# Bringing the inverse softmax sums of 14 head pairs to rows by DMA, and weighing one iteration later

## Chip, cores and metric

The kernel is one program on all 8 NeuronCores of a Trainium2 chip. Each core works on 2 of the 16 batch rows, and no data passes between cores. The metric is the device time in microseconds of the slowest core.

## What is computed

Four sublayers follow each other, each on a layer norm of x that a condition vector scales and shifts, and each added to x through a gate: a gated scan over time, a masked feed-forward, a causal attention with 16 heads of 64 and rotary positions, and a low-rank GELU block. The change lies in the attention, on x of 16 x 256 x 128 in float32:

```python
q = (x @ wq.T), k = (x @ wk.T), v = (x @ wv.T)      # 16 heads of 64
q, k = rotary(q), rotary(k)
scores = q @ k.T * 64**-0.5, -inf above the diagonal
probs = softmax(scores)
out = concat_heads(probs @ v) @ wo.T
```

The softmax is divided out late: the kernel forms exp(scores - max) and its row sums, multiplies the unnormalised probabilities with v, and scales the result by the inverse sum.

## The kernel before

**Units.** Attention on a core is 16 units (`UNITS`): 2 batch rows times 8 pairs of heads. A unit u has the heads 2u and 2u + 1. There are 256 queries and keys, in two tiles of 128 (`NT`), so a head has three 128x128 blocks of probabilities below and on the diagonal.

**Stages of a unit.** `project` (TensorE, L1028) makes q and k of the pair, 512 columns in one PSUM bank. VectorE rotates them with a shuffle (`rotate_swap`, L457) and a product with the cosines (`rotate_cos`, L460), and GpSimd multiplies the shuffled half with the sines (L620) and adds (L629) into `qk`. `scores` (L1044) is 8 matmuls. `row_max` on VectorE (L476, L478, twice a unit) masks and finds the negated maximum. `exps` on ScalarE (L759, L761) makes `probs` and the sums `rsum`, four per partition for a unit. `turn` (L1056) transposes the six blocks of `probs` into the banks 4 and 5, `turned_to_sbuf` (L752, ScalarE) copies each bank to `turned`, and `weigh` (L1076) is 8 matmuls of `val` with `turned`, into the first half of bank 6. The result has the head's 64 dimensions on the partitions (both heads give 128) and the 256 queries along the columns. `scale_heads` (L505, VectorE) multiplies it with the inverse sums into `oT`, and `project_out` (L1102) adds its product with the output weight in bank 7.

**The inverse sums.** `rsum` has the queries on the partitions. `scale_heads` wants them along the columns, the same in all 64 partitions of a head. So `invert` takes the reciprocal (L487), spreads the four values of each partition over 256 columns with a shuffle (`inv_wide`, L489), and `turn` ends with two more transposes (L1061) that bring it to the last 128 columns of the banks 4 and 5. The copy of a bank to `turned` is therefore 512 columns wide, three blocks of probabilities and one of inverses.

**Order of the work.** Each engine has its instructions in an order written out by hand, and semaphores hold them. TensorE's loop over u (up to `UNITS - 2`) is the one that sets the order:

```python
for u in range(UNITS - 2):
    turn(u)
    project(u + AHEAD)      # AHEAD = 4, while there is one
    scores(u + 2)
    weigh(u)
    fill_slot(u)            # a piece of v for later units, or other work, in the second half of bank 6
    project_out(u - 1)
```

VectorE's loop over u is: `scale_heads(u - 1)`, `rotate_swap` and `rotate_cos` of u + 4, `row_max(2u + 4)`, `invert(u + 1)`, `row_max(2u + 5)`. ScalarE's is: `slot_out(u - 1)` (L773, copies the piece of v), `exps(2u + 2)`, `turned_to_sbuf(u)` twice, `exps(2u + 3)`. Semaphore waits that matter here: `scores(u)` waits for `exps(2u - 2)`, since it overwrites that head's bank. `weigh(u)` waits for the copies `turned_out` of its unit and for `scale_heads(u - 1)`, which reads the same half of bank 6. `turned_to_sbuf(u)` waits for `scale_heads(u - 2)`, the last reader of the buffer.

**End of the loop.** In the last iterations VectorE also normalises row 0 for the GELU block (`find_stats`, `normalise` at L324, `modulate` at L332), and TensorE transposes it (`to_d_major`, L845). The last two units come after the loop, with a few steps in another order.

**SyncE.** Its queue issues the loads of inputs and weights at the start, then nothing until it stores x (L293).

Of the kernel before, what the change touches and what calls it, by code (L numbers as in the profile page):

```python
# [6 lines left out]
ALU = mybir.AluOpType  # L7
# [33 lines left out]
SCAN_Y = (4, 3)  # L41
DOWN_Y = (6, 5)
AHEAD = 4
QK_DEPTH = 4
SCORE_BANKS = (2, 1, 3)
TURN_BANKS = (4, 5)
# [8 lines left out]
def program(nc, a, out):  # L55
    ctx = ExitStack()
    with ctx:
# [86 lines left out]
        nmax = sb("nmax", [P, 4, NT])  # L144
        rsum = sb("rsum", [P, 4, NT])
        inv = sb("inv", [P, 2, 2, NT])
        inv_wide = sb("inv_wide", [P, 2, NT, 2 * DH])
        probs = sb("probs", [P, 4, 3 * P])
        turned = sb("turned", [P, 4, 4 * P])
# [19 lines left out]
        s_woT = sem("attention_output_weight_loaded")  # L169
        s_rank_w = sem("low_rank_weights_loaded")  # L170
        s_out = sem("output_stored")


        filler_set = sem("filler_set")
# [90 lines left out]
        @block.sync  # L265
        def _(sp):
            def load_modulation(n):
                sp.dma_start(wmod[:, n // 2, n % 2 * 3 * D:(n % 2 + 1) * 3 * D],
                             a["wmod"][:, n // 2, n % 2 * 3 * D:(n % 2 + 1) * 3 * D]).then_inc(s_mod[n], 16)

            sp.dma_start(row_tiles(0), a["x"][:, 0:NT, :]).then_inc(s_x[0], 16)
            load_modulation(SCAN)
            sp.dma_start(row_tiles(1), a["x"][:, NT:2 * NT, :]).then_inc(s_x[1], 16)
            for dst, name in ((m1T, "m1T"), (m2, "m2")):
                sp.dma_start(dst[0:DH, :], a[name]).then_inc(s_m12, 16)
            sp.wait_ge(cleared, 1)
# [25 lines left out]
        def _(dve):  # L302
# [178 lines left out]
            def invert(u):  # L481

                dve.wait_ge(exp_done, 2 * u + 2)
                if u >= 2:
                    dve.wait_ge(turned_ps, 2 * (u - 2) + 2)
                heads = slice(2 * u % 4, 2 * u % 4 + 2)
                dve.reciprocal(inv[:, u % 2, :, :], rsum[:, heads, :]).then_inc(inverted, 1)  # L487
                dve.wait_ge(inverted, u + 1)
                dve.stream_shuffle(inv_wide[:, u % 2, :, :].rearrange("p j (h d) -> p j h d", h=2),  # L489
                                   inv[:, u % 2, :, :].rearrange("p h j -> p j h").unsqueeze(3).to_broadcast([P, NT, 2, DH]),  # L490
                                   IN_PLACE).then_inc(inv_done, 1)

            def scale_heads(u):

                t, p = u // PAIRS, u % PAIRS
                dve.wait_ge(oT_ps, u + 1)
                if u == TURN_SLOT:
                    dve.wait_ge(each["h"][1], nth("h", ATTEND))
                if u in V_SLOTS:
                    row, _, _ = slot_chunk(u)  # L500
                    dve.wait_ge(L[ATTEND]["v"][row], V_SLOTS.index(u) + 3 if row == 0 else V_SLOTS.index(u) - 3)
# [3 lines left out]
                dve.tensor_tensor(oT[:, u % 2, :].rearrange("p (j t) -> p j t", j=NT),  # L505
                                  weigh_bank(u)[:, 0:T].rearrange("p (j t) -> p j t", j=NT),
                                  turned[:, heads, 3 * P:4 * P], ALU.mult).then_inc(oT_out, 1)

            dve.wait_ge(s_attn_c, 32)
            rotate_swap(0)  # L510
# [20 lines left out]
               .then_inc(negated, 1)  # L531
            find_gate(ATTEND)
            for u in range(UNITS - 1):
                if u >= 1:
                    scale_heads(u - 1)
                if u == PAIRS + 1:
                    apply_gate(ATTEND, 0, bank[OUT_BANK][:, 0:T])
                if u + AHEAD < UNITS:
                    rotate_swap(u + AHEAD)
# [7 lines left out]
                    row_max(2 * u + 5)  # L547
                if u == 6:
                    find_gate(GELU)
                if u == UNITS - 5:  # L550
                    dve.wait_ge(each["x"][0], nth("x", ATTEND))
                    find_stats(GELU, 0)
                    find_moments(GELU, 0)
                if u == UNITS - 4:
                    normalise(GELU, 0)
                if u == UNITS - 3:
                    modulate(GELU, 0, bank[0][:, 0:T])
            scale_heads(UNITS - 2)
            scale_heads(UNITS - 1)

# [116 lines left out]
        def _(act):  # L677
# [68 lines left out]
            def turned_to_sbuf(u, side):  # L746
# [68 lines left out]
        def _(pe):  # L815
# [231 lines left out]
            def turn(u):  # L1047
# [3 lines left out]
                for side in range(2):  # L1051
                    h = 2 * u + side
                    pe.wait_ge(exp_done, h + 1)
                    for blk in range(3):
                        cols = slice(blk * P, (blk + 1) * P)
                        pe.transpose(turn_bank(u, side)[:, cols], probs[:, h % 4, cols], ident[:, :])  # L1056
                if u == UNITS - 1:
                    weigh(u - 1)
                pe.wait_ge(inv_done, u + 1)
                for j in range(NT):  # L1060
                    pe.transpose(turn_bank(u, j)[:, 3 * P:4 * P], inv_wide[:, u % 2, j, :], ident[:, :])\  # L1061
                      .then_inc(turned_ps, 1)

            def weigh(u):
                t, p = u // PAIRS, u % PAIRS
                pe.wait_ge(L[ATTEND]["v"][t], values_needed(u))
                if 1 <= u < UNITS - 1:
                    pe.wait_ge(oT_out, u)
                if u - 1 in V_SLOTS:
                    row, _, _ = slot_chunk(u - 1)  # L1070
                    pe.wait_ge(L[ATTEND]["v"][row], V_SLOTS.index(u - 1) + (3 if row == 0 else -3))
# [62 lines left out]
            for u in range(UNITS - 2):  # L1134
# [93 lines left out]
```

## Time and profile before

| | |
|---|---|
| median of 3 runs | 128.64 us (128.59 to 128.97) |
| the profiled execution | 129.64 us |
| its span, first to last instruction of the slowest core | 127.8 us (cores: 125.0 to 127.8) |
| granted TensorE clock | 1.000 (0.999 on core 1) |
| PE busy | 118.2 us, 93% |
| PEld busy | 86.2 us, 67% |
| DVE busy | 87.1 us, 68% |
| ACT busy | 70.1 us, 55% |
| POOL busy | 60.3 us, 47% |
| DMA | 5.28 MB, nearly all in the first 25 us |

PE is TensorE's matmuls, PEld its weight loads, DVE is VectorE, ACT ScalarE, POOL GpSimd, SPq the queue of SyncE. Busy shares are means over stages with different limits, so they name a candidate and no more; the chain of waits, followed back from the last instruction, says in each stretch what the next step waited for. Attention's steady stretch runs from about 57 to 102 us.

### The profile page before, as it was taken

To read this page: it belongs to the slowest core of one execution; us is meant where nothing else is said; L and a number is where in the kernel's file an instruction comes from. 1 tells how busy PE (TensorE), PEld (TensorE's weight loads), DVE (VectorE), ACT (ScalarE), POOL (GpSimd) and SP (SyncE) were. 2 spreads that over 40 slices of the span, in tenths; PEclk is the share of its full clock that TensorE was granted. 3 is DMA by queue.
4 is the path that set the end of the run, shared out by engine and by line. 5 is a ranking of instruction groups with operands and counts; after the bars stand their busy time and mean duration, and the time that the engine had idled before them with its cause. 6 is when DMAs were issued, how large, how long until landed. Compare 5 with 4: busy or idle time off the path is not lost.

```text
span 127.8 us, 2512 instructions; the slowest of 8 cores (125.0 to 127.8 us)
## 1 busy us (share of the span) xinstructions
PE 118.2 (93%) x772; PEld 86.2 (67%) x772; DVE 87.1 (68%) x348; ACT 70.1 (55%) x218; POOL 60.3 (47%) x64
## 2 busy tenths in 40 slices
PE   5989979999999988799999999999999997969991
PEld 1545746876585855576886787688678765748991
DVE  6545668655779779986787669869766983914411
ACT  3122570373126626757855865685586576954450
POOL 4243170202434919968597867487588750000200
PEclk9999999999999999999999999999999999999999
DMA  3588997000000000000000000000000000000011
GB/s 77 109 209 249 283 294 297 12 0 0 0 0 0 0 0 5 3 0 3 0 3 5 0 0 0 5 0 3 3 0 5 0 0 0 0 0 5 0 44 41
DMA packets 3459, 5.28 MB, mean 41 GB/s; under 512 B 979, under 2 KB 2389, under 8 KB 3446
## 3 DMA queue, kind: packets, MB, share of 16 engines
q1 hardware_dynamic: 2948, 4.99, 13.3%
q0 software_dynamic: 64, 0.13, 0.6%
q8 instruction: 6, 0.10, 0.4%
q10 hardware_dynamic: 434, 0.00, 0.2%
q14 instruction: 7, 0.06, 0.1%
HBM read 4.86 MB, written 0.26 MB: 40 GB/s over the span
## 4 chain that ended last, share of the span: by engine, by line
PE 78%; DVE 7%; DMA 5%; ACT 4%; issue 3%; SPq 1%; POOL 1%; DVEq 0%; ACTq 0%
PE bank L1028 10%; PE bank L1076 10%; PE bank L1044 9%; PE bank L1014 7%; PE bank L1056 7%; PE bank L1102 6%; DMA x<-in_x_dram 5%; PE bank L883 3%; PE bank L888 3%; PE bank L1007 3%; PE bank L917 3%; PE bank L994 3%; PE bank L1061 3%; ACT turned L752 2%; PE bank L879 2%
## 5 line engine op out<-in xcount | busy, mean ns | idle before, releaser
L620 POOL TENSOR_TENSOR rope_b<-rope_s,rope_tab 128x512 f32<-128x512 f32 x16 | 20.4, 1273 | 18.4 <-DVE rope_s L457 16.6
L584 POOL TENSOR_TENSOR rstd<-var_eps,minus_half 128x2 f32<-128x2 f32 x8 | 5.9, 740 | 32.6 <-DVE var_eps L317 32.5
L629 POOL TENSOR_TENSOR qk<-rope_a,rope_b 128x512 f32<-128x512 f32 x15 | 19.1, 1276 | 1.2
L752 ACT ACTIVATE turned<-bank 128x512 f32<-128x512 f32 x32 | 17.4, 596 | 2.7 <-PE bank L1061 2.5
L1028 PE MATMUL bank<-hT,w_attn 128*128 128x256 f32 x64 | 16.7, 383 | 1.1 <-DVE rope_a L460 1.1
L1076 PE MATMUL bank<-turned,val 128*64 128x256 f32 (+1 forms) x128 | 13.9, 338 | 1.6 <-ACT turned L752 1.6
L761 ACT ACTIVATE probs<-bank,nmax 128x256 f32<-128x256 f32 x32 | 15.4, 481 | 0.0
L1044 PE MATMUL bank<-qk 64*128 64x128 f32 (+1 forms) x128 | 14.8, 350 | 0.1
L478 DVE CUSTOM_DVE_ANT_0 bank<-bank,causal 128x256 f32<-128x256 f32 x32 | 14.8, 464 | 0.0
L1076 PEld LDWEIGHTS bank<-turned,val 128*64 128x64 f32 x128 | 8.0, 136 | 8.9 <-issue 6.7
L759 ACT ACTIVATE probs<-bank,nmax 128x128 f32<-128x128 f32 x32 | 11.8, 370 | 3.8 <-DVE nmax L478 3.8
L1056 PE MATMUL bank<-ident,probs 128*128 128x128 f32 x96 | 13.2, 273 | 0.0
L1028 PEld LDWEIGHTS bank<-hT,w_attn 128*128 128x128 f32 x64 | 11.0, 190 | 2.5 <-DVE rope_s L457 1.3
L773 ACT ACTIVATE val<-bank 128x256 f32<-128x256 f32 x12 | 4.6, 383 | 14.5 <-PE bank L1014 14.5
L1044 PEld LDWEIGHTS bank<-qk 64*128 64x128 f32 x128 | 8.4, 186 | 5.5 <-issue 4.1
L457 DVE STREAM_SHUFFLE rope_s<-bank 128x512 f32<-128x512 f32 x16 | 11.7, 729 | 0.0
L476 DVE CUSTOM_DVE_ANT_0 bank<-bank,causal 128x128 f32<-128x128 f32 x32 | 9.4, 294 | 2.9 <-PE bank L1044 2.9
L1056 PEld LDWEIGHTS bank<-ident,probs 128*128 128x128 f32 x96 | 11.0, 141 | 0.4 <-issue 0.3
L460 DVE TENSOR_TENSOR rope_a<-bank,rope_tab 128x512 f32<-128x512 f32 x16 | 10.8, 675 | 0.0
L1014 PE MATMUL bank<-w_attn,hT 128*128 128x256 f32 (+1 forms) x28 | 10.5, 458 | 0.0
L505 DVE TENSOR_TENSOR oT<-bank,turned 128x256 f32<-128x256 f32 x16 | 6.7, 419 | 3.7 <-PE bank L1076 3.7
L457 DVE LOAD_MASK_SELECT rope_s<-bank x16 | 0.2, 14 | 11.8 <-PE bank L1028 11.7
(117 smaller groups left out, 228.5 us busy)
## 6 DMA issues: line engine op xcount, KB each, us to landing
w_attn<-in_w_attn_dram SPq DMA_DIRECT2D x3, 512.0 KB, 8.2
wmod<-in_wmod_dram SPq DMA_DIRECT2D x4, 192.0 KB, 7.1
w<-in_w_dram SPq DMA_DIRECT2D x2, 256.0 KB, 6.7
rope_tab<-in_rope_dram SPq DMA_DIRECT2D x1, 512.0 KB, 9.0
woT<-in_woT_dram SPq DMA_DIRECT2D x1, 512.0 KB, 11.3
x<-in_x_dram SPq DMA_DIRECT2D x2, 128.0 KB, 4.4
out_dram<-x SPq DMA_DIRECT2D x2, 128.0 KB, 1.7
m<-in_m_dram SPq DMA_DIRECT2D x1, 128.0 KB, 7.6
```

The source lines that it names most:

```text
L457: dve.stream_shuffle(rope_s[:, u % 2, :], project_bank(u)[:, :], SWAP).then_inc(swapped, 1)
L478: dve.tensor_tensor_reduce(s[:, P:3 * P], s[:, P:3 * P], causal[:, :], -1.0, FAR, ALU.add, ALU.min, nmax[:, h % 4, 1:2]).then_inc(nmax_don ...
L620: pool.tensor_tensor(rope_b[:, u % 2, :], rope_s[:, u % 2, :], rope_tab[:, 2:4, :].rearrange("p a t -> p (a t)"), ALU.mult)\
L629: pool.tensor_tensor(qk[:, u % QK_DEPTH, :], rope_a[:, u % 2, :], rope_b[:, u % 2, :], ALU.add)\
L752: act.activation(turned[:, h % 4, :], turn_bank(u, side)[:, :], ACT.Copy).then_inc(turned_out, 1)
L759: act.activation(probs[:, h % 4, 0:P], s[:, 0:P], ACT.Exp, bias=nmax[:, h % 4, 0:1], scale=-1.0, accum_out=rsum[:, h % 4, 0:1])
L761: act.activation(probs[:, h % 4, P:3 * P], s[:, P:3 * P], ACT.Exp, bias=nmax[:, h % 4, 1:2], scale=-1.0, accum_out=rsum[:, h % 4, 1:2]).th ...
L1014: return pe.matmul(psum, hT[:, r, tok], w_attn[:, 2, cols], start=True, stop=True)
L1028: last = pe.matmul(project_bank(u)[:, i * T:(i + 1) * T], w_attn[:, i, cols], hT[:, r, :], start=True, stop=True)
L1044: last = pe.matmul(score_bank(h)[:, at], pair[:, queries], pair[:, keys], start=True, stop=True)
L1056: pe.transpose(turn_bank(u, side)[:, cols], probs[:, h % 4, cols], ident[:, :])
L1076: last = pe.matmul(weigh_bank(u)[side, kt * P:T], val[:, t, kt, head * DH:(head + 1) * DH], turned[:, h % 4, 2 * kt * P:(2 + kt) * P], sta ...
```

## The change

`SPREAD_BY_DMA = 14`. For the units 0 to 13, `inv_wide` and its two transposes go. `invert` stops after the reciprocal. SyncE's queue waits for it, stores the 128x4 inverses to a small DRAM tensor so that each head's 256 values lie in one row there (single 4-byte elements), waits until they have landed, and issues two loads, one per head, that each read a row of 1 KB into 64 partitions of `inv_rows`. `scale_heads` reads `inv_rows` in place of `turned`, and ScalarE copies 384 columns of a bank in place of 512. To give the transfers time, `weigh` and `project_out` of a unit come one iteration later, and so do `scale_heads` and the last steps of row 0 (`find_stats`, `normalise`, `modulate`, `to_d_major`). The units 14 and 15 keep the shuffle and the transposes.

```diff
@@ block.sync
+            for u in range(SPREAD_BY_DMA):
+                sp.wait_ge(inverted, u + 1)
+                if u >= 2:
+                    sp.wait_ge(s_inv_rows[u % 2], 16 * 2 * (u // 2))
+                sp.dma_start(inv_row[u % 2].ap().rearrange("h j p -> p h j"), inv[:, u % 2, :, :],
+                             allow_slow_non_contiguous=True).then_inc(s_inv_row, 16)
+                sp.wait_ge(s_inv_row, 16 * (u + 1))
+                if u >= 2:
+                    sp.wait_ge(oT_out, u - 1)
+                for h in range(2):
+                    sp.dma_start(inv_rows[h * DH:(h + 1) * DH, u % 2, :],
+                                 inv_row[u % 2].ap().rearrange("h j p -> h (j p)")[h:h + 1, :].to_broadcast([DH, T]))\
+                      .then_inc(s_inv_rows[u % 2], 16)
@@ invert (VectorE)
                 if u >= 2:
+                    dve.wait_ge(s_inv_row, 16 * min(u - 1, SPREAD_BY_DMA))
+                if u >= SPREAD_BY_DMA + 2:
                     dve.wait_ge(turned_ps, 2 * (u - 2) + 2)
...
-                dve.wait_ge(inverted, u + 1)
-                dve.stream_shuffle(inv_wide[:, u % 2, :, :]...
+                if u >= SPREAD_BY_DMA:
+                    dve.wait_ge(inverted, u + 1)
+                    dve.stream_shuffle(inv_wide[:, u % 2, :, :]...
@@ scale_heads (VectorE)
+                if u < SPREAD_BY_DMA:
+                    dve.wait_ge(s_inv_rows[u % 2], 16 * 2 * (u // 2 + 1))
+                    inverse = inv_rows[:, u % 2, :].rearrange("p (j t) -> p j t", j=NT)
+                else:
+                    inverse = turned[:, heads, 3 * P:4 * P]
@@ VectorE's loop
-                if u >= 1:
-                    scale_heads(u - 1)
+                if u >= 2:
+                    scale_heads(u - 2)
...
-                if u == UNITS - 5:
+                if u == UNITS - 4:
                     dve.wait_ge(each["x"][0], nth("x", ATTEND))
                     find_stats(GELU, 0)
                     find_moments(GELU, 0)
-                if u == UNITS - 4:
+                if u == UNITS - 3:
                     normalise(GELU, 0)
-                if u == UNITS - 3:
+                if u == UNITS - 2:
                     modulate(GELU, 0, bank[0][:, 0:T])
@@ turned_to_sbuf (ScalarE)
-                    act.wait_ge(oT_out, u - 1)
-                act.activation(turned[:, h % 4, :], turn_bank(u, side)[:, :], ACT.Copy).then_inc(turned_out, 1)
+                    act.wait_ge(oT_ps, u - 1)
+                cols = slice(0, (3 if u < SPREAD_BY_DMA else 4) * P)
+                act.activation(turned[:, h % 4, cols], turn_bank(u, side)[:, cols], ACT.Copy).then_inc(turned_out, 1)
@@ turn (TensorE)
-                if u == UNITS - 1:
+                if u >= SPREAD_BY_DMA:
                     weigh(u - 1)
-                pe.wait_ge(inv_done, u + 1)
-                for j in range(NT):
-                    pe.transpose(turn_bank(u, j)[:, 3 * P:4 * P], inv_wide[:, u % 2, j, :], ident[:, :])\
-                      .then_inc(turned_ps, 1)
+                    pe.wait_ge(inv_done, u - SPREAD_BY_DMA + 1)
+                    for j in range(NT):
+                        pe.transpose(turn_bank(u, j)[:, 3 * P:4 * P], inv_wide[:, u % 2, j, :], ident[:, :])\
+                          .then_inc(turned_ps, 1)
@@ TensorE's loop
-                weigh(u)
+                if u >= 1:
+                    weigh(u - 1)
                 fill_slot(u)
-                if u >= 1:
-                    project_out(u - 1)
-                if u == UNITS - 4:
+                if u >= 2:
+                    project_out(u - 2)
+                if u == UNITS - 3:
                     to_d_major(GELU, 0, halves(bank[0]))
             turn(UNITS - 2)
-            project_out(UNITS - 3)
+            project_out(UNITS - 4)
             pe.wait_ge(each["h"][0], nth("h", GELU))
             turn(UNITS - 1)
+            project_out(UNITS - 3)
             weigh(UNITS - 1)
```

The instructions of one iteration of TensorE's loop, before. The rows are line, operation, output <- inputs, shape; `probs` are the six blocks, `inv_wide` the inverses, `turned,val` is `weigh`, `w_attn,hT` the piece of v, `woT,oT` is `project_out`:

```order
L1056 MATMUL bank<-ident,probs 128x128 x6
L1061 MATMUL bank<-ident,inv_wide 128x128 x2
L1028 MATMUL bank<-hT,w_attn 128x256 x2
L1044 MATMUL bank<-qk 128x128 x2
L1044 MATMUL bank<-qk 128x256 x2
L1076 MATMUL bank<-turned,val 64x256 x2
L1076 MATMUL bank<-turned,val 64x128 x2
L1014 MATMUL bank<-w_attn,hT 128x256
L1102 MATMUL bank<-woT,oT 128x128 x2
```

The L1061 row leaves this iteration. The others stay in this order (their lines become L1083, L1055, L1071, L1105, L1041, L1131), with `weigh` and `project_out` now of a unit one lower.

TensorE from the last piece of v to the last product of the output weight, before:

```order
L1014 MATMUL bank<-w_attn,hT 128x256
L1102 MATMUL bank<-woT_gated,oT 128x128 x2
L845 MATMUL bank<-ident,xn 128x128 x2
L1056 MATMUL bank<-ident,probs 128x128 x6
L1061 MATMUL bank<-ident,inv_wide 128x128 x2
L1044 MATMUL bank<-qk 128x128 x2
L1044 MATMUL bank<-qk 128x256 x2
L1076 MATMUL bank<-turned,val 64x256 x2
L1076 MATMUL bank<-turned,val 64x128 x2
L1102 MATMUL bank<-woT_gated,oT 128x128 x2
L1056 MATMUL bank<-ident,probs 128x128 x6
```

And now, in the same place, from the scores of unit 15 on:

```order
L1071 MATMUL bank<-qk 128x256 x2
L1105 MATMUL bank<-turned,val 64x256 x2
L1105 MATMUL bank<-turned,val 64x128 x2
L1131 MATMUL bank<-woT_gated,oT 128x128 x2
L872 MATMUL bank<-ident,xn 128x128 x2
L1083 MATMUL bank<-ident,probs 128x128 x6
L1105 MATMUL bank<-turned,val 64x256 x2
L1105 MATMUL bank<-turned,val 64x128 x2
L1090 MATMUL bank<-ident,inv_wide 128x128 x2
L1131 MATMUL bank<-woT_gated,oT 128x128 x2
L1083 MATMUL bank<-ident,probs 128x128 x6
```

The transposes of row 0 (`xn`) moved from ahead of unit 13's `turn` and `scores(15)` to behind them, right ahead of unit 14's `turn`; and `weigh(13)` stands between unit 14's blocks and its inverses.

SyncE's queue after its last load of a weight, for each of the 14 units:

```order
L300 DMA inverse_row<-inv 128x4x1
L306 DMA inv_rows<-inverse_row 64x256 x2
```

Before, the queue had nothing between the load of `woT` and the two stores of x.

## Rows read from the trace of the kernel before

**Rows 1.** The page, part 1: busy time of the engines.
```profile
PE 118.2 (93%) x772; PEld 86.2 (67%) x772; DVE 87.1 (68%) x348; ACT 70.1 (55%) x218; POOL 60.3 (47%) x64
```

**Rows 2.** Chain that ended last, one iteration: start us, us, what.
```profile
65.57 0.45 PE bank L1102 x4
66.02 0.66 PE bank L1056 x6
66.67 0.22 PE bank L1061 x2
66.89 0.86 PE bank L1028 x4
67.75 0.86 PE bank L1044 x8
68.61 0.80 PE bank L1076 x8
69.41 0.63 PE bank L1014 x2
```

**Rows 3.** Timeline of DVE, same iteration: start us, us, engine, line, operation, idle before.
```profile
65.14 0.17 DVE L487 RECIPROCAL inv<-rsum 128x4 f32<-128x4 f32 x1
65.34 0.44 DVE L489 STREAM_SHUFFLE inv_wide<-inv 128x256 f32<-128x256 f32 x1
...
66.27 0.43 DVE L505 TENSOR_TENSOR oT<-bank,turned 128x256 f32<-128x256 f32 x1
67.80 0.01 DVE L457 LOAD_MASK_SELECT rope_s<-bank  x1 [1.10 <-PE bank L1028]
```

**Rows 4.** Timeline of ACT, same iteration.
```profile
66.82 1.08 ACT L752 ACTIVATE turned<-bank 128x512 f32<-128x512 f32 x2
...
70.08 0.39 ACT L773 ACTIVATE val<-bank 128x256 f32<-128x256 f32 x1 [1.37 <-PE bank L1014]
```

**Rows 5.** The chain again, start of the loop.
```profile
51.52 0.57 DVE rope_a L460
...
53.74 0.87 PE bank L1028 x4
54.60 0.86 PE bank L1044 x8
...
57.34 0.66 PE bank L1056 x6
```

**Rows 6.** Timeline of ACT, start of the loop: exps of head 4.
```profile
52.93 0.35 ACT L759 ACTIVATE probs<-bank,nmax 128x128 f32<-128x128 f32 x1
...
53.63 0.20 ACT L761 ACTIVATION_READ_ACCUMULATOR probs<-bank,nmax 128x1 f32 x1
```

**Rows 7.** The chain again, end of the loop.
```profile
101.33 0.45 PE bank L1102 x4
...
102.70 0.36 issue
...
105.89 0.35 DVE xn L324
...
106.29 0.44 PE bank L845 x2
...
115.77 1.23 PE bank L1102 x8
```

**Rows 8.** DMA issues: names, queue, count, KB, us from issue to landing.
```profile
out_dram<-x SPq DMA_DIRECT2D x2, 128.0 KB, 1.7
cT<-in_cT_dram ACTq DMA_DIRECT2D x1, 2.0 KB, 2.8
wg<-in_wg_dram ACTq DMA_DIRECT2D x1, 0.5 KB, 3.8
bg<-in_bg_dram ACTq DMA_DIRECT2D x1, 0.5 KB, 6.5
```

**Rows 9.** The stores of x: time that the queue needs to issue one.
```profile
L293 SPq DMA_DIRECT2D out_dram<-x x2: 344/346/348, 122.1 to 125.7; - x2
```

More of the change, by code:

```diff
@@ L43 @@
 AHEAD = 4
+SPREAD_BY_DMA = 14
 QK_DEPTH = 4
@@ L146, in program @@
         inv = sb("inv", [P, 2, 2, NT])
+        inv_rows = sb("inv_rows", [P, 2, T])
+        inv_row = [nc.dram_tensor(f"inverse_row_{i}", [2, NT, P], F32) for i in range(2)]
         inv_wide = sb("inv_wide", [P, 2, NT, 2 * DH])
@@ L171, in program @@
         s_out = sem("output_stored")
+        s_inv_row = sem("inverse_rows_stored")
+        s_inv_rows = [sem(f"inverse_rows_loaded_{i}") for i in range(2)]
         filler_set = sem("filler_set")
@@ L487, in invert @@
                 dve.reciprocal(inv[:, u % 2, :, :], rsum[:, heads, :]).then_inc(inverted, 1)
-                dve.wait_ge(inverted, u + 1)
-                dve.stream_shuffle(inv_wide[:, u % 2, :, :].rearrange("p j (h d) -> p j h d", h=2),
-                                   inv[:, u % 2, :, :].rearrange("p h j -> p j h").unsqueeze(3).to_broadcast([P, NT, 2, DH]),
-                                   IN_PLACE).then_inc(inv_done, 1)
+                if u >= SPREAD_BY_DMA:
+                    dve.wait_ge(inverted, u + 1)
+                    dve.stream_shuffle(inv_wide[:, u % 2, :, :].rearrange("p j (h d) -> p j h d", h=2),
+                                       inv[:, u % 2, :, :].rearrange("p h j -> p j h").unsqueeze(3)
+                                       .to_broadcast([P, NT, 2, DH]), IN_PLACE).then_inc(inv_done, 1)
             def scale_heads(u):
-                t, p = u // PAIRS, u % PAIRS
                 dve.wait_ge(oT_ps, u + 1)
-                if u == TURN_SLOT:
+                if u + 1 == TURN_SLOT:
                     dve.wait_ge(each["h"][1], nth("h", ATTEND))
-                if u in V_SLOTS:
-                    row, _, _ = slot_chunk(u)
-                    dve.wait_ge(L[ATTEND]["v"][row], V_SLOTS.index(u) + 3 if row == 0 else V_SLOTS.index(u) - 3)
+                if u + 1 in V_SLOTS:
+                    row, _, _ = slot_chunk(u + 1)
+                    dve.wait_ge(L[ATTEND]["v"][row], V_SLOTS.index(u + 1) + 3 if row == 0 else V_SLOTS.index(u + 1) - 3)
                 if u >= 2:
@@ L504, in scale_heads @@
                 heads = slice(2 * u % 4, 2 * u % 4 + 2)
+                if u < SPREAD_BY_DMA:
[3 more added lines that the diff above has]
+                    inverse = turned[:, heads, 3 * P:4 * P]
                 dve.tensor_tensor(oT[:, u % 2, :].rearrange("p (j t) -> p j t", j=NT),
                                   weigh_bank(u)[:, 0:T].rearrange("p (j t) -> p j t", j=NT),
-                                  turned[:, heads, 3 * P:4 * P], ALU.mult).then_inc(oT_out, 1)
+                                  inverse, ALU.mult).then_inc(oT_out, 1)
             dve.wait_ge(s_attn_c, 32)
@@ L533, in _ @@
             for u in range(UNITS - 1):
-                if u >= 1:
-                    scale_heads(u - 1)
-                if u == PAIRS + 1:
+                if u >= 2:
+                    scale_heads(u - 2)
+                if u == PAIRS + 2:
                     apply_gate(ATTEND, 0, bank[OUT_BANK][:, 0:T])
@@ L553, in _ @@
                     find_moments(GELU, 0)
-                if u == UNITS - 4:
+                if u == UNITS - 3:
                     normalise(GELU, 0)
-                if u == UNITS - 3:
+                if u == UNITS - 2:
                     modulate(GELU, 0, bank[0][:, 0:T])
+            scale_heads(UNITS - 3)
             scale_heads(UNITS - 2)
@@ L1055, in turn @@
                         cols = slice(blk * P, (blk + 1) * P)
-                        pe.transpose(turn_bank(u, side)[:, cols], probs[:, h % 4, cols], ident[:, :])
-                if u == UNITS - 1:
+                        last = pe.transpose(turn_bank(u, side)[:, cols], probs[:, h % 4, cols], ident[:, :])
+                    if u < SPREAD_BY_DMA:
+                        last.then_inc(turned_ps, 1)
+                if u >= SPREAD_BY_DMA:
                     weigh(u - 1)
-                pe.wait_ge(inv_done, u + 1)
-                for j in range(NT):
-                    pe.transpose(turn_bank(u, j)[:, 3 * P:4 * P], inv_wide[:, u % 2, j, :], ident[:, :])\
-                      .then_inc(turned_ps, 1)
+                    pe.wait_ge(inv_done, u - SPREAD_BY_DMA + 1)
+                    for j in range(NT):
+                        pe.transpose(turn_bank(u, j)[:, 3 * P:4 * P], inv_wide[:, u % 2, j, :], ident[:, :])\
+                          .then_inc(turned_ps, 1)
             def weigh(u):
@@ L1068, in weigh @@
                     pe.wait_ge(oT_out, u)
-                if u - 1 in V_SLOTS:
-                    row, _, _ = slot_chunk(u - 1)
-                    pe.wait_ge(L[ATTEND]["v"][row], V_SLOTS.index(u - 1) + (3 if row == 0 else -3))
+                if u in V_SLOTS:
+                    row, _, _ = slot_chunk(u)
+                    pe.wait_ge(L[ATTEND]["v"][row], V_SLOTS.index(u) + (3 if row == 0 else -3))
                 pe.wait_ge(turned_out, 2 * u + 2)
```

## Prediction
> **What bounds the kernel now.** I read the page first: PE is busy 93% of the span, DVE 68%, ACT 55% [rows 1]. That names TensorE as a candidate only. The chain of waits decides. In one iteration of the steady loop [rows 2] every step is PE: `project_out` 0.45 us, six transposes 0.66, the two transposes of the inverses 0.22, `project` 0.86, `scores` 0.86, `weigh` 0.80, the piece of v 0.63, together 4.48 us. The reader is to see that nothing but PE stands in it: TensorE never waits, and the period of a unit is the sum of its matmuls. The same iteration on the others shows their room: DVE sat idle 1.10 us before its shuffle, held by PE [rows 3], and ACT 1.37 us before it copied v, also held by PE [rows 4]. So work taken from PE shortens the loop, and work taken from DVE or ACT does not, until their idle time is used up. At both ends of the loop it is different: there the chain runs through DVE and ACT [rows 5, 7].
>
> **The change part by part.**
>
> *TensorE, steady loop.* An iteration loses the two transposes of the inverses, 0.22 us in the chain [rows 2]. The period falls from 4.48 to about 4.26 us. For the units 2 to 11, whose iterations are all PE, that is 10 x 0.22 = 2.2 us.
>
> *TensorE, start of the loop.* Before, `project` of unit 5 began at 53.74 [rows 5], behind the transposes of unit 1's inverses, which had waited for DVE's shuffle. Now it waits only for `rotate_cos`, which ends at 51.52 + 0.57 = 52.09. `scores(3)` then waits for `exps` of head 4, which end at 53.63 + 0.20 = 53.83 [rows 6]; I take 53.95, against 54.60 before [rows 5]. Next come `weigh(0)` 0.80 and v 0.63, but no `project_out`, which came one iteration later. Unit 2's `turn` starts at 53.95 + 0.86 + 0.80 + 0.63 = 56.24 in place of 57.34 [rows 5]: 1.1 us earlier. In this the two removals of the units 0 and 1 are contained, and so is what is late next, the exponentials.
>
> *TensorE, end of the loop.* I count from the end of the last piece of v but one, 101.33 [rows 7]; from there to the end of the last `project_out`, 115.77 + 1.23 = 117.00, it is 15.67 us now. In the new order: `scores(14)` still start 1.37 later (102.70 [rows 7]), since they wait for ACT and not for the transposes. After them `weigh` and v end at 3.67. ACT copies v (0.3) and does `exps(28)` (0.9, [rows 6] from first to last), so `scores(15)` run from 5.05 to 5.92. DVE's two `row_max` end at about 7.15 (0.55 to 0.6 each, by the room between the shuffle and the scaling in [rows 3]), the reciprocal and the shuffle of unit 14 at 7.75 (0.54), and only then `normalise` of row 0 at 8.3 (two of 0.35 less their overlap, [rows 7]), because it was moved behind `invert(14)`. PE has nothing to do from 7.2 to 8.35. Then in series: transposes of row 0 0.44, `turn(14)` 0.66, `weigh(13)` 0.85, inverses 0.25, two copies of 512 columns 1.08 [rows 4] and a hop of 0.15, `weigh(14)` 0.85, inverses 0.25, two copies and a hop 1.25, `weigh(15)` 0.87, two `project_out` 1.23. It ends at 16.25: 0.6 us longer than now.
>
> *DVE* loses 14 shuffles of 0.44 us [rows 3]. *ACT* copies 384 columns in place of 512, 28 times. Both I cost at nothing: their idle time of 1.10 and 1.37 us an iteration hides them, and it grows by 0.1 to 0.2 us here. Were PE's cover gone, a copy's time would count, as it does in the last two units, which the change leaves at 512 columns.
>
> *The transfers.* For each unit SyncE's queue now issues three. Behind it waits nothing until the stores of x at the end, so the stores of x are not held. Who waits for the rows is `scale_heads`, with all of DVE's later work behind it, and then `weigh` of the next unit. The inverse is ready at 65.14 + 0.17 = 65.31; the scaling after it comes at 66.27 [rows 3], and the unit's own comes two iterations behind that, at 66.27 - 0.34 + 2 x 4.26 = 74.45. That leaves 9.1 us. Call T the time of the store from issue to landing. A load of 64 KB I take at 1.7 us, as the store of 128 KB took [rows 8], and an issue at 0.35 [rows 9]. The round trip is T + 0.2 (two hops) + 0.35 + 1.7 = T + 2.25. The queue itself works unit by unit, and is taken for T + 0.2 + 2 x 0.35 + 0.1, about T + 1.0.
>
> No row shows T: no store of 4-byte pieces is in the trace. From below it is bounded by the store of x, 1.7 us; from above by the load of `bg`, 6.5 us, 128 pieces of 4 bytes issued while the DMA engines were full. Between lie `cT`, 2.8, and `wg`, 3.8 [rows 8]. I take 2.8: `cT` has the same 128 x 4 values and went out first, ahead of the crowd, and here the DMA engines are idle. Then the queue is taken for 3.8 us of 4.26, and the rows arrive after 5.05 us of the 9.1. It costs nothing.
>
> *Sum.* 1.1 + 2.2 - 0.6 = 2.7 us less. The profiled execution took 129.64 us and would take 126.9; its median is 1.0 lower than that, 128.64, so **125.9 us**.
>
> What speaks against T = 2.8 is the pattern. The row of `cT` is of 16 contiguous bytes a partition on both sides; this store writes 512 single elements. The Trainium skill (DMA: Bandwidth & Descriptors, Rules for kernel authors) says that a non-contiguous last dimension becomes one descriptor per element, and its Specifications that below 512 B the DMA does a read-modify-write. By the row the sum is 125.9 us; by that rule T is more, and what it would make of the time is the first rival.
>
> **The rivals.**
>
> *1. The store is slow, and SyncE's queue sets the pace (slower, 0.20).* Mechanism: the queue waits for each store before it issues the loads, and takes the next unit only then. If T + 1.0 exceeds 4.26, each of some 13 units adds T - 3.26 of lateness; the first 9.1 - (T + 2.25) us are absorbed, and the rest holds `scale_heads` and with it PE. The loss is 14 T - 49.2 us: zero at T = 3.5, and equal to the gain of 2.7 at T = 3.7, from where the change is slower. At `wg`'s 3.8 it is 4.0, so 128.64 - 2.7 + 4.0 = 129.9 us; at 4.5 it is 13.8, so 140 us; at `bg`'s 6.5, 168 us. For it: four times as many pieces as any of the small rows have. Against it: `wg` and `bg` shared the engines with megabytes of weights, and these stores share them with nothing.
>
> *2. The ends take back more than I count (faster by less, 0.13).* Then the start gives 0.3 rather than 1.1 (if another late step of DVE or ACT holds unit 1's iteration, as `exps` does), or the end costs 1.2 rather than 0.6. The time would be 127.3 us. For it: the chain at the ends already runs through three engines, and each moved step can be late there. Against it: the steady part, 2.2 us, does not depend on it.
>
> *3. The store lies just at the limit (no change, 0.05).* T between 3.5 and 3.7: 126 to 128.6 us, and I count it with the unchanged.
>
> **How the numbers follow.** 0.62 for the forecast, 0.13, 0.05 and 0.20 for the rivals. A measurement of this kernel can tell about 0.3%, 0.4 us, from no change. Faster by more than that: 0.62 and 0.10 of rival 2, so 0.72. Within it: 0.03 of rival 2 and rival 3, so 0.08. Slower: 0.20. The forecast's own range is 124.8 (the end costs nothing and ACT lets unit 1 go earlier) to 127; the range for 8 in 10 reaches up through the rivals 2 and 3 to 129.2, and leaves out most of rival 1.
>
> **What would show it.** In the profile after: no L1090 rows (`inv_wide` transposes) except four at the end; the chain all PE in the middle with a period near 4.26 us; DVE's idle time before its shuffle still ended by PE; a store's landing near 2.8 us and the queue of SyncE waiting mostly for DVE's reciprocal; and at the end PE idle for about 1 us, released by `xn`, ahead of unit 14. I am wrong if `oT` waits for a DMA in the steady loop, if SyncE waits mostly for its own store, or if the period stays above 4.4 us with PE waiting for ACT or DVE.

## The result and the profile after

The changed kernel takes 313.77 us (311.05 to 319.05, 4 runs), the kernel before 128.68 us: a ratio of 2.430 (95% interval 2.414 to 2.447). The chip has a slower state, in which a whole program takes some per cent longer; every ratio here leaves out the runs in it, one of these four among them (319.05). The forecast was 125.9 us with a range up to 129.2. It was wrong by far, and on the side of its first rival.

The page of the changed kernel, parts 1 and 2; it answers to [rows 1].

```profile
PE 143.4 (46%) x744; PEld 103.7 (33%) x744; DVE 84.5 (27%) x320; ACT 68.9 (22%) x218; POOL 60.0 (19%) x64
...
PE   7799997273060804307170700833330603221396
...
PEclk9999999957586775956875675689575765555579
```

PE fell from 93% of the span to 46%, and no other engine took its place. From the eighth of the 40 slices on, PE works in short bursts. The clock that PE was granted fell too, in many slices to 5 or 6 tenths; 0.50 is its lower level of 1.2 GHz.

The chain of waits of the changed kernel, over four units of the steady loop. It stands where [rows 2] stood, which were PE and nothing else.

```profile
63.31 16.42 DMA inverse_row<-inv
79.73 0.02 issue
79.75 0.45 SPq L306
...
80.23 0.60 SPq L306
...
80.95 16.85 DMA inverse_row<-inv
...
97.81 0.44 SPq L306
...
98.30 0.59 SPq L306
...
98.98 17.56 DMA inverse_row<-inv
...
117.74 13.55 DMA inverse_row<-inv
```

The whole chain is one loop on SyncE's queue: store, wait for it, issue two loads, next store. From 98.98 to 117.74 it takes 18.76 us for one unit, of which the store is 17.56; over all 14 units a store took from 10.16 to 22.02 us. PE's forecast period of 4.26 us is nowhere in it.

Who waited for whom on SyncE's queue of the changed kernel: us in total, times, longest.

```profile
SPq L306 <- DMA inverse_row<-inv: 221.1, 14, 21.4
SPq L300 <- DVE inv L507: 28.8, 1, 28.8
```

Its DMA issues: count, KB, us from issue to landing.

```profile
inv_rows<-inverse_row SPq DMA_DIRECT2D x28, 64.0 KB, 4.1
```

A load took 4.1 us in the median, where the prediction assumed 1.7. DVE and PE in its timeline, for one unit:

```profile
101.01 0.42 DVE L530 TENSOR_TENSOR oT<-bank,inv_rows 128x256 f32<-128x256 f32 x1 [2.25 <-DMA inv_rows<-inverse_row]
...
101.54 1.55 PE L1105 MATMUL bank<-turned,val 128*64 128x256 f32 x8 [10.32 <-issue]
...
116.64 0.18 DVE L507 RECIPROCAL inv<-rsum 128x4 f32<-128x4 f32 x1 [13.33 <-DMA inverse_row<-inv]
```

All 14 stores were waited for, 221.1 / 14 = 15.8 us each, to which 0.54 us of issue come: T = 16.3 us where the prediction took 2.8. The queue waited for the reciprocal only once, for the first unit. DVE met the lateness in two places: at the scaling, which waits for the rows, and at the reciprocal, which waits until the store of two units before has landed, so that its buffer is free. `weigh` on PE then came after 10.32 us without a matmul. Its eight matmuls took 1.55 us, against 0.87 in the timeline of before, for the clock was granted at 0.50 from 98 to 102 us. The row of before:

```profile
68.54 0.87 PE L1076 MATMUL bank<-turned,val 128*64 128x256 f32 x8
```

The size agrees with the rival's mechanism: 14 units x (16.3 + 1.2 - 4.26) = 185 us, and 313.77 - 128.68 = 185.1. That is closer than it deserves, since the absorbed lateness and the gain on PE are left out on one side and the slower clock on the other.

**Where in the store the time lies.** Busy time by stretch, for the store issued at 117.74 that landed at 131.28. Columns: stretch, its length, PE, PEld, DVE, ACT and POOL busy, clock, share of the DMA engines, GB/s.

```profile
120.00:121.00 1.00, 0.00 (x0) 0.00 (x0) 0.16 (x1) 0.00 (x0) 0.00 (x0) 0.50 0.45 51
121.00:125.00 4.00, 3.63 (x16) 2.83 (x17) 2.13 (x8) 0.90 (x4) 2.53 (x2) 0.50 0.00 0
125.00:131.00 6.00, 3.00 (x18) 2.22 (x16) 0.00 (x0) 1.27 (x4) 0.00 (x0) 0.90 0.00 0
```

By 121 us the DMA engines had nothing left to move. For the last 10 us they stand at a share of 0.00, and still the store was not reported as landed. So these 10 us are not the moving of 512 pieces by the DMA engines, but something after it. The Trainium skill (DMA: Bandwidth & Descriptors, Anatomy of one DMA), where it takes apart a DMA issued by GpSimd, says that the semaphore can fire only when the last byte is confirmed in the target memory. This store is SyncE's, and its trace fits the same account, with 10 us between the last DMA activity and the landing.

### The profile page after: what moved, and what is told of

Same layout as the page of the kernel before. It is cut to its first block, busy times and chain, and to the rows that moved or that the text cites. A ratio compares the mean times of both kernels' runs of the same rounds, so it can differ in the third digit from the quotient of the medians.

```text
span 312.5 us, 2503 instructions; the slowest of 8 cores (306.5 to 312.5 us)
## 1 busy us (share of the span) xinstructions
PE 143.4 (46%) x744; PEld 103.7 (33%) x744; DVE 84.5 (27%) x320; ACT 68.9 (22%) x218; POOL 60.0 (19%) x64
## 4 chain that ended last, share of the span: by engine, by line
DMA 76%; PE 12%; SPq 5%; issue 2%; DVE 2%; ACT 1%; POOL 0%; DVEq 0%
DMA inverse_row<-inv 73%; SPq L306 5%; DMA m<-in_m_dram 3%; PE bank L910 1%; PE bank L915 1%; PE bank L1034 1%; PE bank L1021 1%; PE bank L1105 1%; PE bank L1055 1%; PE bank L906 1%; PE bank L944 1%; PE bank L1083 0%; DVE hid L403 0%; PE bank L1131 0%; PE bank L901 0%
## 5 line engine op out<-in xcount | busy, mean ns | idle before, releaser
L1105 PE MATMUL bank<-turned,val 128*64 128x256 f32 (+1 forms) x128 | 24.0, 524 | 139.9 <-issue 139.7
L1105 PEld LDWEIGHTS bank<-turned,val 128*64 128x64 f32 x128 | 13.3, 211 | 151.0 <-issue 150.6
L507 DVE RECIPROCAL inv<-rsum 128x4 f32<-128x4 f32 x16 | 2.8, 177 | 114.0 <-DMA inverse_row<-inv 113.4
L530 DVE TENSOR_TENSOR oT<-bank,inv_rows 128x256 f32<-128x256 f32 x14 | 5.9, 424 | 81.9 <-DMA inv_rows<-inverse_row 81.9
L1083 PE MATMUL bank<-ident,probs 128*128 128x128 f32 x96 | 19.2, 357 | 9.2 <-DVE hT L350 9.2
L779 ACT ACTIVATE turned<-bank 128x384 f32<-128x384 f32 (+1 forms) x32 | 15.1, 504 | 36.7 <-PE bank L1090 33.7
L1083 PEld LDWEIGHTS bank<-ident,probs 128*128 128x128 f32 x96 | 17.0, 196 | 10.0 <-DVE hT L350 9.5
L1055 PE MATMUL bank<-hT,w_attn 128*128 128x256 f32 x64 | 18.1, 407 | 1.9 <-DVE rope_a L478 1.9
L1071 PE MATMUL bank<-qk 64*128 64x128 f32 (+1 forms) x128 | 15.7, 365 | 6.5 <-ACT probs L788 6.4
L1041 PE MATMUL bank<-w_attn,hT 128*128 128x256 f32 (+1 forms) x28 | 15.8, 660 | 0.0
L496 DVE CUSTOM_DVE_ANT_0 bank<-bank,causal 128x256 f32<-128x256 f32 x32 | 14.9, 464 | 0.0
L1055 PEld LDWEIGHTS bank<-hT,w_attn 128*128 128x128 f32 x64 | 12.3, 213 | 3.7 <-DVE rope_s L475 2.3
L1071 PEld LDWEIGHTS bank<-qk 64*128 64x128 f32 x128 | 9.0, 197 | 12.4 <-issue 11.6
```

The costliest lines, as they stand in the source:

```text
L496: dve.tensor_tensor_reduce(s[:, P:3 * P], s[:, P:3 * P], causal[:, :], -1.0, FAR, ALU.add, ALU.min, nmax[:, h % 4, 1:2]).then_inc(nmax_don ...
L779: act.activation(turned[:, h % 4, cols], turn_bank(u, side)[:, cols], ACT.Copy).then_inc(turned_out, 1)
L1041: return pe.matmul(psum, hT[:, r, tok], w_attn[:, 2, cols], start=True, stop=True)
L1055: last = pe.matmul(project_bank(u)[:, i * T:(i + 1) * T], w_attn[:, i, cols], hT[:, r, :], start=True, stop=True)
L1071: last = pe.matmul(score_bank(h)[:, at], pair[:, queries], pair[:, keys], start=True, stop=True)
L1083: last = pe.transpose(turn_bank(u, side)[:, cols], probs[:, h % 4, cols], ident[:, :])
```

## The experiments

Three theories of the store stood against each other. **P**: each piece costs time, wherever it goes. **D**: each small write to DRAM costs time. **L**: small writes that lie close together in DRAM wait for each other. In the changed kernel the 512 values of a unit lie side by side in 2 KB, so 64 bytes have 16 writers. Writers to 64 bytes are used below as the measure of how densely the pieces lie; the 64 bytes are a guess at the size of the stretch that they share, and e7_space8 and e8_space64 come back to it. Waits are given for the slowest core, and their range over all eight in the table at the end.

### e1_pieces16: 128 pieces of 16 bytes

```diff
-        inv_row = [nc.dram_tensor(f"inverse_row_{i}", [2, NT, P], F32) for i in range(2)]
+        inv_row = [nc.dram_tensor(f"inverse_row_{i}", [P, 2 * NT], F32) for i in range(2)]
...
-                sp.dma_start(inv_row[u % 2].ap().rearrange("h j p -> p h j"), inv[:, u % 2, :, :],
+                sp.dma_start(inv_row[u % 2].ap(), inv[:, u % 2, :, :].rearrange("p h j -> p (h j)"))
```

> The store of the inverses keeps its 2 KB and its place in DRAM, but goes out as 128 contiguous pieces of 16 bytes, in the order they have on the partitions (the loads read the same 2 KB, so the values land in the wrong columns: this kernel leaves out the reordering of the inverses). Theory P, the time goes with the number of pieces: the store takes about a quarter of the 15.8 us that the queue waited on average, 4 to 6 us, and the kernel 150 to 180 us. Theory L, 4-byte writes that fall into the same line of DRAM wait for each other: 4 writers a 64-byte line in place of 16, so also about a quarter, 4 to 6 us. Theory D, every single-element write to DRAM is slow by itself: a quarter of the writes, 4 to 6 us. If the store stays at 15 us, it is none of them, but the DRAM round trip of a store that others read.

145.87 us; the store landed after 4.1 us, and the queue waited 47.1 / 14 = 3.4 us for it:

```profile
SPq L305 <- DMA inverse_row<-inv: 47.1, 14, 5.2
...
inverse_row<-inv SPq DMA_DIRECT2D x14, 2.0 KB, 4.1
```

All three theories had foretold a quarter of the wait, 4 to 6 us, and 150 to 180 us for the kernel; both came out a little lower. It shows that the data's way through DRAM and back is not at fault, and no more.

### e2_apart: the same 512 pieces, 512 bytes apart

```diff
+        inv_row = [nc.dram_tensor(f"inverse_row_{i}", [2, NT, P, P], F32) for i in range(2)]
...
+                sp.dma_start(inv_row[u % 2].ap()[:, :, :, 0].rearrange("h j p -> p h j"), inv[:, u % 2, :, :],
...
+                                 a["rope"][h:h + 1, 0, :].to_broadcast([DH, T]))
```

> 512 pieces of 4 bytes as in the changed kernel, but each goes to a place of its own, 512 bytes from the next; the two loads read a row of the rotary table in DRAM (this kernel leaves out the use of the inverses). Theory L (shared lines): the store falls to 2 to 4 us and the kernel to 125 to 140 us. Theory P (number of pieces) and theory D (each small write to DRAM): the store stays near 15.8 us, the kernel near 314 us.

127.76 us, under the kernel before beside it (128.77). The same number of pieces, of the same size, to the same memory. Their places differ, and so does the source of the two loads, which e3_quarter below shares. Whom the queue waited for:

```profile
SPq L300 <- DVE inv L507: 41.6, 9, 30.9
SPq L311 <- DVE x L593: 18.1, 2, 14.9
SPq L306 <- DMA inverse_row<-inv: 15.9, 13, 2.1
```

The landing of its stores, among the DMA issues:

```profile
inverse_row<-inv SPq DMA_DIRECT2D x14, 2.0 KB, 2.3
```

The wait fell from 221.1 to 15.9 us in total, and a store landed after 2.3 us. P and D had foretold no change, and neither can be the main cost; L stands.

### e3_quarter: 128 pieces of 4 bytes, side by side

```diff
+                sp.dma_start(inv_row[u % 2].ap()[0:1, 0:1, :].rearrange("h j p -> p (h j)"), inv[:, u % 2, 0, 0:1],
```

> Only one of the four columns is stored, 128 pieces of 4 bytes to 512 adjacent bytes, so 16 writers a 64-byte line as in the changed kernel, but on 8 lines and not 32; the loads read a row of the rotary table (this kernel leaves out the use of the inverses and three quarters of the store). Theory P and theory D: a quarter, 4 to 6 us, kernel 150 to 180 us. Theory L, if a line is served alone and lines beside each other: the store stays near 15 us, kernel near 310 us; if lines share one queue, it cannot be told from P here.

267.34 us. The queue waited 176.1 / 14 = 12.6 us a store:

```profile
SPq L306 <- DMA inverse_row<-inv: 176.1, 14, 19.7
```

A quarter of the pieces and of the bytes, and four fifths of the wait on the slowest core. It has as many pieces as e1_pieces16, which waited 3.4 us, and the same loads as e2_apart, so the number of pieces alone does not make it slow, and the source of the loads does not either. What the long waits have in common is how densely the pieces lie: 16 writers to 64 bytes in this kernel and in the changed one, 4 in e1_pieces16. L, with stretches of 64 bytes served beside each other, had foretold a wait near 15 us and 310 us for the kernel, so it is not the whole account. The cores also differ widely: here the wait is 8.0 to 12.6 us and the span 205.4 to 265.5 us, while in the changed kernel the wait is 14.9 to 15.9 on every core. With the same density, fewer pieces do wait less.

### e4_sbuf: 512 pieces of 4 bytes into SBUF

```diff
+        inv_row = [sb(f"inv_row_{i}", [P, 2, NT, 2]) for i in range(2)]
...
+                sp.dma_start(inv_row[u % 2][:, :, :, 0], inv[:, u % 2, :, :],
```

> 512 pieces of 4 bytes again, but written into SBUF (every second element of a tile of 128 partitions) in place of DRAM; the loads read a row of the rotary table (this kernel leaves out the use of the inverses). Theory P (pieces cost the DMA engines their time, wherever they go): the store stays near 15.8 us, kernel near 314 us. Theories D and L (the time lies in DRAM): the store takes 2 to 3 us, SyncE's queue is free again in under 4.3 us, and the kernel takes 125 to 128 us.

126.20 us; a store landed after 2.0 us. So P falls a second time.

```profile
inv_row<-inv SPq DMA_DIRECT2D x14, 2.0 KB, 2.0
```

This kernel is also the changed one with its store made cheap and its loads from another tensor, and shows what the prediction's other terms were worth. Its chain in the steady loop:

```profile
72.13 0.66 PE bank L1083 x6
72.78 0.87 PE bank L1055 x4
73.65 0.86 PE bank L1071 x8
74.50 0.80 PE bank L1105 x8
75.30 0.63 PE bank L1041 x2
```

It is all PE again, and L1055, `project`, comes every 4.25 us (72.78 and 77.03 in the chain).

### e5_shift_only: no transfer, but the later order

```diff
-SPREAD_BY_DMA = 14
+SPREAD_BY_DMA = 0
+LATE = 14
...
-                if u >= SPREAD_BY_DMA:
+                if u >= LATE:
                     weigh(u - 1)
...
-                    act.wait_ge(oT_ps, u - 1)
+                    act.wait_ge(oT_out, u - 1)
```

> No transfers at all: every unit keeps its shuffle, its two transposes of the inverses and the copy of 512 columns, and only the weighing and what follows it come one iteration later. By the prediction's working the later order gives about 0.9 us at the start of the loop (1.1 less one removal of 0.22) and takes 0.6 us or more at its end, so 128 to 129 us, no change within 0.5 us. If the shift itself were at fault for the time of the changed kernel, it would be far above 129 us.

129.56 us (10 runs), a ratio to the kernel before of 1.0053 (1.0028 to 1.0079). So the order alone costs about 0.7 us, a little more than expected, and has no part in the 185 us. The start of the loop gave less without the removal: from unit 0's first transpose to unit 2's it took 55.31 - 44.85 = 10.46 us, against 10.90 before. The end took more: from the scores of unit 14 to the end of the last `project_out` 116.25 - 100.84 = 15.41 us, against 14.30 before. PE in the timeline of this kernel (core 1), at its end:

```profile
106.22 0.71 PE L1131 MATMUL bank<-woT_gated,oT 128*128 128x128 f32 x4
108.34 0.44 PE L873 MATMUL bank<-ident,xn 128*128 128x128 f32 x2 [1.40 <-DVE xn L343]
```

The wait is the one that the prediction named: `normalise`, moved behind `invert(14)`.

### e6_blocks: a store whose pieces share no 64 bytes, in a whole kernel

VectorE turns the four columns of inverses in blocks of 32 x 32, so that 32 neighbouring queries of one head and tile lie in one partition, and the store has pieces of 128 bytes.

```diff
+                if u < SPREAD_BY_DMA:
+                    dve.wait_ge(inverted, u + 1)
+                    dve.transpose(inv_turned[:, u % 2, :], inv32[:, u % 2, :]).then_inc(inv_in_rows, 1)
...
+        inv_row = [nc.dram_tensor(f"inverse_row_{i}", [32, 4, 32], F32) for i in range(2)]
...
-                sp.wait_ge(inverted, u + 1)
+                sp.wait_ge(inv_in_rows, u + 1)
...
+                sp.dma_start(inv_row[u % 2].ap().rearrange("c b r -> b c r"), inv_turned[:, u % 2, :],
...
+                                 inv_row[u % 2].ap()[0:4].rearrange("(h j) b r -> h (j b r)", h=2)[h:h + 1, :].to_broadcast([DH, T]))
```

> The whole computation, and the changed kernel's order, but VectorE first turns the inverses in blocks of 32 x 32 (one added instruction of 32 columns a unit), so that each 128-byte piece of the store has 32 neighbouring queries of one head and tile and no line of DRAM has two writers. Theory L (writers to one line wait for each other): the store takes 2.2 to 3 us, the queue of SyncE needs about 4.2 us a unit, the rows come in time, and the kernel takes 126 to 128 us, faster than before by 0.5 to 2%. Theory P (number of pieces, here 128): 5 to 6 us a store and 150 us or more.

126.45 us (6 runs), a ratio of 0.9835 (0.9788 to 0.9882): what the change was after, 1.65% faster than before. The store carries 16 KB, eight times the bytes, of which 2 KB are used. The waits of SyncE's queue:

```profile
SPq L302 <- DVE inv_turned L513: 44.1, 13, 31.0
...
SPq L308 <- DMA inverse_row<-inv_turned: 14.1, 12, 1.8
```

DVE in the timeline of the steady loop:

```profile
71.48 0.21 DVE L513 STREAM_TRANSPOSE inv_turned<-inv 128x32 f32<-128x32 f32 x1
...
73.72 0.01 DVE L478 LOAD_MASK_SELECT rope_s<-bank  x1 [1.08 <-PE bank L1061]
```

The queue waits for the inverses of nearly every unit, so it is ahead of them. The added instruction takes 0.21 us on DVE, whose idle time before the shuffle is still 1.08 us and still ended by PE: it costs nothing.

### e7_space8 and e8_space64: how large the shared stretch is

Both are e2_apart with another distance (`[2, NT, P, 2]` and `[2, NT, P, 16]` for the DRAM tensor). The expectations below take the cost of a writer found for 64 bytes over to a larger stretch, and that step does not hold, as the text behind them shows.

> 512 single elements, each 8 bytes from the next, so 8 writers share 64 bytes (loads from the rotary table, use of the inverses left out). If the unit in which they wait is 64 bytes, at about 0.85 us a writer (14 to 16 us for 16), the store takes 6 to 8 us and the kernel 170 to 210 us. If the unit is larger, 512 bytes or more, its length hardly changes with 8-byte steps: 12 to 16 us and above 260 us.

> 512 single elements, each 64 bytes from the next (loads from the rotary table, use of the inverses left out). If the unit is 64 bytes, each write has its own, and the store takes 2.3 us as at 512 bytes apart, kernel 126 to 128 us. If the unit is 512 bytes, 8 writers share one: 6 us or more and 160 us or more.

8 bytes apart: 192.91 us. 64 bytes apart: 127.07 us. Giving each write 64 bytes of its own is therefore enough to take the wait nearly to its floor: 1.2 to 2.4 us over the cores, against 1.1 to 1.6 at 512 bytes.

These two runs do not say how large the shared stretch is. In every kernel with a long wait the pieces lie evenly, so half the density means half the writers to a stretch of any size. If the stretch were 512 bytes, the changed kernel would have 128 writers to it and a cost of 15.8 / 128 = 0.12 us each. e7_space8 with its 64 would then wait 7.9 us (measured 7.2), and e8_space64 with 8 would wait 1 us above its floor, which the spread of the cores there does not rule out. So the size stays open. The stores of e7_space8 among its DMA issues landed after 7.7 us:

```profile
inverse_row<-inv SPq DMA_DIRECT2D x14, 2.0 KB, 7.7
```

and those of e8_space64 after 2.9:

```profile
inverse_row<-inv SPq DMA_DIRECT2D x14, 2.0 KB, 2.9
```

### e10_pieces16_apart: 16-byte pieces, each in 64 bytes of its own

```diff
+        inv_row = [nc.dram_tensor(f"inverse_row_{i}", [P, 16], F32) for i in range(2)]
...
+                sp.dma_start(inv_row[u % 2].ap()[:, 0:4], inv[:, u % 2, :, :].rearrange("p h j -> p (h j)"))
```

> e1_pieces16 with each 16-byte piece in 64 bytes of its own (128 pieces as there, loads from the rotary table, use of the inverses left out). In e1_pieces16, 4 writers shared 64 bytes, the queue waited 3.4 us a store and the kernel took 145.87 us. If sharing is what it waited for, the wait falls to 1.5 us or less and the kernel takes 124.5 to 127 us; if it is the writing of pieces under some size, it stays at 3.4 us and above 140 us.

126.38 us. The queue waited 9.2 us in all for 12 of the stores, and one landed after 1.6 us, against 4.1 in e1_pieces16 with the same pieces packed:

```profile
SPq L305 <- DMA inverse_row<-inv: 9.2, 12, 1.6
...
inverse_row<-inv SPq DMA_DIRECT2D x14, 2.0 KB, 1.6
```

The Trainium skill (DMA: Bandwidth & Descriptors, Specifications) says that below 512 B the DMA does a read-modify-write; here a store of 16-byte pieces with room around them takes what the store of 1 KB pieces took, 1.7 us [rows 8]. Whether a read-modify-write took place no run shows. The size of the pieces alone costs nothing that these runs show.

### e9_early_norm: the end of the loop

e6_blocks with `normalise` of row 0 ahead of the last maximum and of `invert(14)`.

```diff
                 if u == UNITS - 3:
+                    normalise(GELU, 0)
                     row_max(2 * u + 5)
                 invert(u + 1)
...
-                if u == UNITS - 3:
-                    normalise(GELU, 0)
```

> The blocks version (e6_blocks) with one step moved: in the iteration of unit 13, VectorE normalises row 0 before the second maximum and the inversion of unit 14, and not after them. In e6_blocks TensorE waited there for xn until 105.66 us, although it had been through with its work 2 us before. If that wait is on the path, as the prediction's term for the end of the loop says, unit 14's blocks are transposed about 1 us earlier and the kernel takes 125.2 to 126.0 us, against 126.45. If it is covered by another wait (the copies of unit 14 wait for the inverses anyway), nothing changes within 0.3 us.

125.67 us (6 runs), a ratio of 0.9764 (0.9724 to 0.9804): the fastest version of this study. In its chain the transposes of row 0 (L877) now follow `project_out` (L1136) without a wait, and the next wait, behind the blocks of unit 14, is 0.42 us:

```profile
104.02 0.64 PE bank L1136 x4
104.66 0.28 PE bank L877 x2
104.95 0.66 PE bank L1088 x6
105.60 0.42 issue
```

In the chains the transposes of row 0 began 104.66 - 45.33 = 59.33 us after unit 0's, in e6_blocks 105.70 - 45.35 = 60.35. Of the 1.0 us between them, 0.7 reached the end of the last `project_out` (67.6 and 68.3 us after unit 0's transposes).

### The stores side by side

The wait is SyncE's total for the store over the number of waits, without the issue, 0.3 to 0.7 us in the median. It is given for the slowest core, and in brackets from the lowest to the highest of the eight.

| kernel | pieces | bytes each | writers to 64 bytes | wait for a store, us | kernel, us |
|---|---|---|---|---|---|
| changed | 512 | 4 | 16 | 15.8 (14.9 to 15.9) | 313.77 |
| e3_quarter | 128 | 4 | 16 | 12.6 (8.0 to 12.6) | 267.34 |
| e7_space8 | 512 | 4 | 8 | 7.2 (4.8 to 7.2) | 192.91 |
| e1_pieces16 | 128 | 16 | 4 | 3.4 (3.1 to 3.4) | 145.87 |
| e8_space64 | 512 | 4 | 1 | 2.4 (1.2 to 2.4) | 127.07 |
| e2_apart | 512 | 4 | 1 | 1.2 (1.1 to 1.6) | 127.76 |
| e6_blocks | 128 | 128 | 1 | 1.2 (1.0 to 1.4) | 126.45 |
| e10_pieces16_apart | 128 | 16 | 1 | 0.8 (0.6 to 1.2) | 126.38 |
| e4_sbuf (to SBUF) | 512 | 4 | (none) | 0.9 (0.9 to 1.1) | 126.20 |

The wait follows the fourth column: divided by it, the four longest waits are 0.5 to 1 us. The second column counts for less, but not for nothing: at 16 writers, four times the pieces wait 1.2 to 2 times as long. The kernel time follows the wait from about 3 us on, where it begins to fill the period of a unit.

## Why the prediction was wrong, point by point

**The bound on T failed.** This is the step. The prediction put T, the store's time, between the 1.7 us of the store of x and the 6.5 us of the load of `bg`, and took 2.8 from `cT`. T was 16.3. The two bounding rows did not bound it: one is a store of large pieces and the others are loads, and none writes small pieces side by side into DRAM. The argument against a large T, that these transfers share the DMA engines with nothing, was true and beside the point, since in the last 10 us of the store the DMA engines stood idle (share 0.00). A bound from the nearest rows holds only if the rows load what the new work loads, and here that was one small place in DRAM, and not the queue or the engines.

**The rule was weighed for the wrong cost.** The two sentences of the Trainium skill were read as so many more pieces to handle. e2_apart and e4_sbuf show 512 pieces at 2.0 to 2.3 us, so the number of pieces, the cost that the prediction feared, would not have hurt.

**Rival 1's mechanism held.** SyncE's queue sets the pace, at T + 1.2 us a unit against the T + 1.0 of its formula. The formula gives at T = 16.3 a loss of 14 x 16.3 - 49.2 = 179 us, less 2.7 of gain: 305 us. Its chance of 0.20 and its prices (130 to 168 us) rested on the same bound as the forecast's T. e1_pieces16 tests the formula in the middle: T = 4.1 gives 134 us, and 145.87 were measured. That is too low. Its two loads took 1.08 us to issue, and once 2.61, against the assumed 0.70, and landed after 3.5 us against 1.7, which goes the right way. From the store at 67.02 to the one at 115.25 its queue took 6.0 us a unit, 4.5 for the store on the mean and 1.6 for the rest, where the formula has 5.1; over these eight units that is 7 of the 12 us. The rest was not traced.

**The other terms of the sum were right, with small errors.** From unit 0's first transpose to the end of the last `project_out` I read 117.00 - 46.27 = 70.73 us before. In e4_sbuf, where the store is cheap, it is 113.59 - 45.33 = 68.26: 2.5 us less, forecast 2.7.
- Start: unit 2's transposes came 9.89 us after unit 0's (55.22 - 45.33) in place of 10.90. That is 1.0 us, forecast 1.1, and `scores(3)` indeed waited for `exps` of head 4.
- Steady: a period of 4.25 us, forecast 4.26.
- End: from the scores of unit 14, 98.56 to 113.59, it took 15.03 us in place of 14.30, so 0.7 us more, forecast 0.6. PE waited 1.02 us for `xn` where 1.15 were foreseen.
- ACT and DVE cost nothing: e6_blocks even added 0.21 us a unit to DVE.
- A load landed after 2.6 us in e4_sbuf, forecast 1.7. The room of 9.1 us for the rows took it in.

**The forecast time itself** would have been the time of the change with a store like that of e4_sbuf (126.20 us) or e6_blocks (126.45), not of the change as it was written.

**Open.** Where the writers wait, in the memory or on the way to it, is not shown: the trace ends at the DMA engines. The delay is not confined to the bytes of the store: in e3_quarter and e7_space8 the loads of the rotary table, issued right ahead of the next store, landed after 3.7 and 5.8 us in the median (the longest after 15.8), against 2.6 in e2_apart. Whether it matters that neighbouring values came from different DMA engines, and whether the other cores' stores add to it, was not tried. How large the stretch is that writers share is open, as said above. So is why e3_quarter waits less than the changed kernel at the same density, and why its cores differ so widely.

## What to carry to other kernels

- When a small transfer replaces work on an engine, price its completion at the target, and not only its packets. A row of the trace bounds it only if it goes to the same memory in the same pattern; where none does, the upper end of the range is open until that store is timed.
- Do not let single elements from different partitions lie side by side in DRAM where something waits for the store. Give each 64 bytes of its own, which was enough here, or first turn them on VectorE in blocks of 32 x 32 (0.21 us here), so that the store has pieces of 128 bytes.
- A queue that waits for its own store before the next step has a period of its own. Compare that period, and not only the latency, with the period of the loop that it serves.

## What the runs showed of the hardware that I had not expected

- Small writes to DRAM from different partitions that lie close together land late, in proportion to how densely they lie: the queue waited 0.5 to 1 us for each writer to 64 bytes (table above), and in the stretch looked at the DMA engines stood idle for the last 10 us. With 64 bytes for each write the wait was 1.2 to 2.4 us.
- 512 pieces of 4 bytes into SBUF landed after 2.0 us, hardly more than the 1.7 us of the stores of 128 KB to DRAM.
- A PE that worked in bursts was granted the clock at 0.50 in many stretches: 8 matmuls of `weigh` took 1.55 us in place of 0.87. In the changed kernel this came on top of the wait, and it went away with it: the clock of e6_blocks is 1.000 on all cores.
